# Graph layer, last stage: part of the next chunk's row sums placed between the two node products

## Chip, cores and metric

One NeuronCore of a Trainium2 chip runs the whole program; the other cores are idle. The time is device microseconds (us) of one execution; the figure to be predicted is the median over executions. The profile shown is one execution, seen by the hardware profiler. Five engines run their own instruction streams and meet only through semaphores: PE (TensorE, matrix products), DVE (VectorE), ACT (ScalarE), POOL (GpSimd) and SP (SyncE, which here only starts transfers).

## The reference, cut to what matters

Two graph layers over 3125 nodes of 512 values and 50000 edges sorted by destination. The change is in the second layer:

```python
h = jnp.maximum(_layernorm(x, axis=-1), 0.0)
agg = segment_sum(h[src], dst, num_segments=3125)     # sum of the rows of a node's neighbours
ah = agg / in_deg[:, None]                            # in_deg = max(number of edges, 1)
x = x + h @ W1.T + b1 + ah @ W2.T + b2
```

## The kernel before, in words

The first layer (attention) and the normalisation are done when the last stage begins, about 1290 us into the span; by then the table `h2tab` in memory holds h. The last stage goes through the destination nodes in 25 windows of 125 nodes. The edges of a window make one chunk g of at most 17 x 128 edges (here every window fits one chunk, so there are 25, g = 0 to 24). For each chunk:

- POOL (`gather`, L516) fetches h of the source node of each edge with 17 indirect transfers, one per tile t of 128 edges, into `late_rows[:, b, t, :]`. There are two buffers b, used in turn. The tiles fall in four parts, `PARTS = [(0, 3), (3, 4), (7, 5), (12, 5)]` (first tile, count), each with its own semaphores `rows_in` (landed) and `rows_free` (used up). The list of rows, `idx`, comes from DVE.
- PE sums the rows per node: a product of the one-hot matrix `late_oh` of a tile with the tile's rows, added up in `aggp` in PSUM (L979). A product of two float32 operands goes over PE in two passes. Six tiles, t = 1 and 2 (in part 0) and t = 3 to 6 (in part 1), are instead split into two operands of a faster format: `heads` (the rounded rows, L976) and the tails, the rows less their heads (written back over `late_rows`, L977). ACT makes the heads in `make_heads(n, ...)`: one instruction that rounds all tiles of the part (L754), and then one copy per tile into `copied` in PSUM (L759). There are two `copied` buffers, so the third copy waits for the first tail. DVE makes a tail per copy in `make_tails(n, ...)` (L1483). `HEADED` has the two headed parts, n = 0 (two tiles) and n = 1 (four tiles).
- PE also counts edges per node (`degp`, L970), from `oh_sum`, which DVE makes of the one-hot (`sum_hot`, L1428). DVE divides (`acc`, `rden`, then `win_out`, L1496 to L1502).
- The node product: `product(.., 0, 1)` is h of the window times W1, `product(.., 1, 0)` is the mean `win_out` times W2, both added in the same PSUM tile `wide[b]` (L814, eight matmul records each). I call them product 0 and product 1. Each needs its left operand with columns turned to partitions: PE transposes four blocks (`fin_cols`, L960) into `turn[k]`, and ACT copies them to `ncol[k]` (`fin_turned`, L745), k = 0 for h of the window (`nrow`), k = 1 for `win_out`.
- DVE adds bias and residual (L1516, L1519), SP stores the window (`store_out`, L471), and after the store has landed SP loads `nrow` for a later chunk (`load_rows`, L464), in the program order `load_rows(g+1)`, `load_chunk(g+3)`, `store_out(g)`.

The order on each engine is written out by hand, and each engine takes its instructions strictly in that order. Before the change, one round g is:

- PE: all four parts of chunk g; product 0; transposes of `win_out`; transposes of the next `nrow`; product 1.
- ACT: `make_heads(0)` for g+1; copy of `win_out` columns; copy of `nrow` columns; `make_heads(1)` for g+1.
- DVE: indices for g+2; `acc` to `win_out`; `make_tails(0)` for g+1; decoding and one-hot for g+2 (`next_hot`); `make_tails(1)` for g+1; bias and residual; `sum_hot`.

The rounds for g = 0 to 25 are unrolled; where a step belongs to chunk 25 or later, it stands in a branch on the number of chunks (`given`, L294).

Of the kernel before, what the change touches and what calls it, by code (L numbers as in the profile page):

```python
# [10 lines left out]
def build(nc, io):  # L11
# [4 lines left out]
    F32, F32R, BF16, F16, I32 = mybir.dt.float32, mybir.dt.float32r, mybir.dt.bfloat16, mybir.dt.float16, mybir.dt.int32  # L16
# [11 lines left out]
    CT = 17  # L28
# [20 lines left out]
    with ctx:  # L49
# [19 lines left out]
        late_rows = sb("late_rows", [128, 2, CT, D], F32R)  # L69
# [18 lines left out]
        nrow = node[0:WIN, 0:1024].rearrange("p (b d) -> p b d", b=2)  # L88
# [10 lines left out]
        late_oh = sb("late_oh", [128, 2, CT, WIN], F32R)  # L99
# [16 lines left out]
        oh_sum = junk[:, 0, 0:2 * WIN].rearrange("p (b n) -> p b n", b=2)  # L116
        HEADED = [(1, 2, 0), (3, 4, 1)]
        HEADS = sum(k for _, k, _ in HEADED)
        HEAD_AT = {t: n for n, t in enumerate(t for t0, k, _ in HEADED for t in range(t0, t0 + k))}
# [3 lines left out]
        heads = sb("heads", [128, HEADS, D], F32R)  # L123
# [165 lines left out]
        def given(eng, condition, body):  # L289

            if condition is True:
                body()
            elif condition is not False:
                with eng.If(condition):  # L294
                    body()

        def within(g, count):
            return True if isinstance(g, int) and g < NW else g < count
# [9 lines left out]
        def chunks(eng, count, body):  # L308

            def pair(i):  # L310
                for b in range(2):
                    given(eng, within(i * 2 + b, count), lambda: body(i * 2 + b, b, i))
            rounds(eng, count, pair)
# [251 lines left out]
        def _(act):  # L565
# [175 lines left out]
            def fin_turned(k, n, free):  # L741

                act.wait_ge(s5["turn_ready"], n)
                act.sem_inc(free, 1)
                act.activation(ncol[:, k, :, :], turn[k][:, 0:KC * WIN].rearrange("p (c n) -> p c n", c=KC), ACT.Copy).then_inc(s5["col_ready"], 1)  # L745
# [3 lines left out]
            def make_heads(n, g, b, i):  # L749

                t0, k, part = HEADED[n]
                act.wait_ge(ag["rows_in"][b][part], (i + 1) * PARTS[part][1] * 16)
                act.wait_ge(ag["rows_free"][part], g + 2)
                act.activation(heads[:, HEAD_AT[t0]:HEAD_AT[t0] + k, :], late_rows[:, b, t0:t0 + k, :].bitcast(F32), ACT.Copy)  # L754
                for t in range(t0, t0 + k):
                    m = g * HEADS + HEAD_AT[t]
                    if not isinstance(m, int) or m >= 2:
                        act.wait_ge(tail_made, m - 1)
                    act.activation(copied[HEAD_AT[t] % 2], late_rows[:, b, t, :].bitcast(F32), ACT.Copy).then_inc(head_made, 1)  # L759
# [2 lines left out]

            def fin(g, b, i):
                given(act, within(g + 1, count1), lambda: make_heads(0, g + 1, 1 - b, i + b))
                fin_turned(1, g * 2 + 2, ag["out_free"])
                fin_turned(0, g * 2 + 3, s5["row_free"])
                given(act, within(g + 1, count1), lambda: make_heads(1, g + 1, 1 - b, i + b))
            chunks(act, count1, fin)


        @block.tensor
        def _(pe):
# [184 lines left out]
            def fin_cols(src, k):  # L957

                for c in range(KC):
                    last = pe.transpose(turn[k][:, c * WIN:(c + 1) * WIN], src[:, c * 128:(c + 1) * 128], ident[0:WIN, 0:WIN])  # L960
                last.then_inc(s5["turn_ready"], 1)

            pe.wait_ge(load5[0], 16 * len(ROW_SPLIT))
            fin_cols(nrow[:, 0, :], 0)

            def agg(g, b, i):

                pe.wait_ge(ag["kept"], g + 1)
                pe.wait_ge(ag["acc_free"], g + 1)
                pe.matmul(degp, oh_sum[:, b, :], ones[:, 0:1], start=True, stop=True)  # L970
                for n, (t0, k) in enumerate(PARTS):
                    pe.wait_ge(ag["rows_in"][b][n], (i + 1) * k * 16)
                    for t in range(t0, t0 + k):
                        if t in HEAD_AT:
                            pe.wait_ge(tail_made, g * HEADS + HEAD_AT[t] + 1)
                            pe.matmul(aggp, late_oh[:, b, t, :], heads[:, HEAD_AT[t], :], start=False, stop=False)  # L976
                            last = pe.matmul(aggp, late_oh[:, b, t, :], late_rows[:, b, t, :], start=False, stop=False)  # L977
                        else:
                            last = pe.matmul(aggp, late_oh[:, b, t, :].bitcast(F32), late_rows[:, b, t, :].bitcast(F32), start=t == 0, stop=t == CT - 1)  # L979
                    last.then_inc(ag["acc_ready"] if n == len(PARTS) - 1 else ag["rows_free"][n], 1)  # L980

                pe.wait_ge(s5["sum_free"], g + 1)
                pe.wait_ge(s5["col_ready"], g * 2 + 1)
                product(wide[b][0:WIN, 0:D], 0, 1, stop=False)
                pe.wait_ge(ag["acc_ready"], g + 1)
                pe.sem_inc(ag["rows_free"][len(PARTS) - 1], 1)
                pe.wait_ge(ag["out_ready"], g + 1)
                fin_cols(win_out, 1)
                pe.wait_ge(load5[1 - b], (i + b + 1) * 16 * len(ROW_SPLIT))
                fin_cols(nrow[:, 1 - b, :], 0)  # L990

                pe.wait_ge(s5["col_ready"], g * 2 + 2)
                product(wide[b][0:WIN, 0:D], 1, 0, start=False).then_inc(s5["sum_ready"], 1)
            chunks(pe, count1, agg)

# [2 lines left out]
        def _(dve):  # L998
# [479 lines left out]
            def make_tails(n, g, b):  # L1478

                t0, k, _ = HEADED[n]  # L1480
                for t in range(t0, t0 + k):
                    dve.wait_ge(head_made, g * HEADS + HEAD_AT[t] + 1)
                    dve.tensor_tensor(late_rows[:, b, t, :], copied[HEAD_AT[t] % 2], heads[:, HEAD_AT[t], :].bitcast(F32), ALU.subtract).then_inc(tail_made, 1)  # L1483
# [3 lines left out]
            def agg(g, b, i):  # L1487
                st = Steps(ag["step"], g, 5)
                keep = first_chunk[0:WIN, b, :]

                def next_ids():
                    dve.wait_ge(ag["rows_in"][b][len(PARTS) - 1], (i + 1) * PARTS[-1][1] * 16)
                    row_ids(ag, b, i + 1)
                given(dve, within(g + 2, count1), next_ids)
                dve.wait_ge(ag["acc_ready"], g + 1)
                st.mark(dve.scalar_tensor_tensor(acc[:, :], acc[:, :], keep, aggp, ALU.mult, ALU.add))  # L1496
                st.then(dve.scalar_tensor_tensor(den[:, 0:1], den[:, 0:1], keep, degp, ALU.mult, ALU.add))
                dve.sem_inc(ag["acc_free"], 1)
                st.then(dve.tensor_scalar(rden[:, 0:1], den[:, 0:1], 1.0, None, ALU.max))
                st.then(dve.reciprocal(rden[:, 0:1], rden[:, 0:1]))  # L1500
                dve.wait_ge(ag["out_free"], g + 1)
                st.then(dve.tensor_scalar(win_out[:, :], acc[:, :], rden[:, 0:1], None, ALU.mult))  # L1502
                dve.sem_inc(ag["out_ready"], 1)
                st.end()
                def next_hot():
                    decode(ag, g + 2, b, i + 1, whole_decode=False)
                    dve.wait_ge(ag["decode"], g * 3 + 9)
                    late_hot(g + 2, b)
                given(dve, within(g + 1, count1), lambda: make_tails(0, g + 1, 1 - b))
                given(dve, within(g + 2, count1), next_hot)  # L1510
                given(dve, within(g + 1, count1), lambda: make_tails(1, g + 1, 1 - b))

                w = dve.value_load(chunk_i[0:1, 1, 3, bass.ds(g + LAG, 1)], min_val=0, max_val=NW - 1)
                out = wide[b][0:WIN, 0:D]
                dve.wait_ge(s5["sum_ready"], g + 1)
                dve.tensor_tensor(out, out, last_bias[0], ALU.add).then_inc(s5["step"], 1)  # L1516
                dve.wait_ge(s5["step"], g + 1)
                dve.wait_ge(s5["out_free"], g + 1)
                dve.tensor_tensor(nout[:, b, 0, :], out, x_sb[:, bass.ds(w, 1), :].rearrange("p a d -> p (a d)"), ALU.add).then_inc(s5["out_ready"], 1)  # L1519
                dve.wait_ge(s5["out_ready"], g + 1)  # L1520
                dve.sem_inc(s5["sum_free"], 1)
                given(dve, within(g + 2, count1), lambda: sum_hot(g + 2, b))
# [24 lines left out]
```

## Time and profile before

| | us |
|---|---|
| median of three executions | 1844.64 (1843.34 to 1847.96) |
| the profiled execution, its own time | 1847.4 |
| its span, first to last instruction | 1845.5 |
| busy in the span: PE, DVE, ACT, POOL | 1601.9, 1423.8, 1162.3, 1094.2 |

Times in the trace are microseconds from the start of the span. A timeline row has the start, the time from there to the end of the last merged instruction, engine, line, operation, output and inputs, a count of merged instructions, and in brackets the engine's idle time before it and what ended it. Matmuls overlap in a pipeline, so the start of one to the start of the next tells more than the duration. "PEld" is the load of a matmul's stationary operand, "SPq" a transfer issued by SP.

### The profile page before, as it was taken

Reading aid. Unit: us, or ns where it says so; the run is one execution under the profiler, and the core shown is the slowest. Engines: PE = TensorE matmul, PEld = TensorE weight load, DVE = VectorE, ACT = ScalarE, POOL = GpSimd, SP = SyncE. Lnnn points to the kernel's source line nnn. Section 1 sums busy time; section 2 is a strip of 40 time slices with the busy share of each in tenths; the row PEclk is TensorE's granted clock in tenths of the full one; section 3 lists DMA queues with packets and bytes.
Section 4 is the critical chain, followed back from the end, with each engine's and each line's share of the span. In section 5 each row is a group of like instructions: output and inputs, shape, how many; then the busy total and the mean of one; then the engine's idle time right before and its main releaser. Section 6 shows DMA issues by size and latency. Waiting matters only on the chain.

```text
span 1845.5 us, 24672 instructions
## 1 busy us (share of the span) xinstructions
PE 1601.9 (87%) x5735; PEld 955.4 (52%) x5735; DVE 1423.8 (77%) x2732; ACT 1162.3 (63%) x3986; POOL 1094.2 (59%) x1321
## 2 busy tenths in 40 slices
PE   4999952988889898898888988897799999999998
PEld 2444421666666666666666666443344454444444
DVE  7999896889889888898888987367466666666663
ACT  3655526599999999999999999243333333333331
POOL 0000005778888878788787882011777777777773
PEclk9999975999999999999999999898899999999999
DMA  8222217546566565666646652863778778887774
GB/s 196 72 82 70 70 56 210 169 142 191 143 186 184 162 190 149 188 174 170 191 140 190 173 170 60 191 167 101 223 234 234 233 233 233 237 236 234 233 233 144
DMA packets 133205, 318.10 MB, mean 172 GB/s; under 512 B 41908, under 2 KB 42158, under 8 KB 133044
## 3 DMA queue, kind: packets, MB, share of 16 engines
q0 software_dynamic: 70240, 229.93, 43.3%
q1 hardware_dynamic: 62804, 86.44, 17.0%
q8 instruction: 50, 0.82, 0.2%
q14 instruction: 111, 0.91, 0.2%
HBM read 280.43 MB, written 35.86 MB: 171 GB/s over the span
## 4 chain that ended last, share of the span: by engine, by line
PE 38%; POOL 21%; issue 18%; DVE 17%; DMA 4%; DVEq 1%; ACT 1%; SPq 0%; POOLq 0%; ACTq 0%
POOL late_rows L516 21%; PE wide L814 12%; PE sums L877 11%; PE wide L905 9%; DVE nodes L1380 3%; DMA h2tab<-node 2%; DVE nodes L1326 2%; DVE nodes L1371 1%; PE wide L827 1%; DVE node L1267 1%; PE wide L832 1%; PE wide L809 1%; PE sums L979 1%; DMA nodes<-x 1%; DVE junk L1388 1%
## 5 line engine op out<-in xcount | busy, mean ns | idle before, releaser
L665 ACT ACTIVATE nodes<-arena,nodes 128x64 f32<-128x64 f32 x2840 | 682.8, 332 | 1.1 <-PE sums L877 1.1
L516 POOL DMA_INDIRECT arena<-ktab,idx x425 | 425.9, 1002 | 167.3 <-issue 128.7
L877 PE MATMUL sums<-nodes,oh 128*125 128x260 f32 x1768 | 460.5, 402 | 43.8 <-DVE nodes L1326 43.8
L516 POOL DMA_INDIRECT late_rows<-h2tab,idx x425 | 403.1, 949 | 135.7 <-issue 135.7
L814 PE MATMUL wide<-w_sb,node 128*125 128x512 f32 x1000 | 463.6, 607 | 17.8 <-ACT node L578 9.0
L877 PEld LDWEIGHTS sums<-nodes,oh 128*125 128x125 f32 x1768 | 337.6, 196 | 119.1 <-DVE nodes L1326 55.5
L905 PE MATMUL wide<-q_win,node 125*128 125x512 bf16 x1275 | 312.0, 382 | 5.7 <-issue 5.7
L814 PEld LDWEIGHTS wide<-w_sb,node 128*125 128x125 f32 x1000 | 185.6, 192 | 226.3 <-issue 201.2
L1371 DVE TENSOR_TENSOR nodes<-wide,arena 128x1024 f32<-128x1024 f32 (+1 forms) x225 | 258.5, 1158 | 13.0 <-PE wide L905 12.3
L979 PE MATMUL sums<-late_rows,late_oh 128*125 128x512 f32 x550 | 251.7, 601 | 14.6 <-DMA late_rows<-h2tab,idx 14.6
L1380 DVE TENSOR_REDUCE nodes<-nodes 128x16 f32<-128x1024 f32 (+1 forms) x225 | 256.8, 1151 | 0.0
L540 POOL TENSOR_SCALAR oh<-iota,loc 128x125 f32<-128x125 f32 x425 | 245.9, 593 | 0.8
L754 ACT ACTIVATE heads<-late_rows 128x1024 fp32r<-128x1024 f32 (+1 forms) x50 | 74.2, 1485 | 257.5 <-DMA late_rows<-h2tab,idx 257.5
L905 PEld LDWEIGHTS wide<-q_win,node 125*128 125x128 bf16 x1275 | 178.1, 141 | 96.0 <-issue 10.1
L979 PEld LDWEIGHTS sums<-late_rows,late_oh 128*125 128x125 f32 x550 | 99.9, 188 | 131.8 <-issue 98.9
L522 POOL DMA_DIRECT2D sorted_tab<-arena x2 | 1.2, 608 | 271.5 <-DVE arena L1183 271.5
L1483 DVE TENSOR_TENSOR late_rows<-wide,heads 128x512 fp32r<-128x512 f32 x150 | 96.6, 686 | 30.0 <-ACT wide L759 22.5
L1137 DVE TENSOR_TENSOR arena<-arena 128x256 f32<-128x256 f32 x272 | 112.8, 415 | 0.0
L1136 DVE TENSOR_TENSOR arena<-arena 128x256 f32<-128x256 f32 x272 | 112.5, 414 | 0.0
L1496 DVE SCALAR_TENSOR_TENSOR acc<-acc,first_chunk,sums 125x512 f32<-125x512 f32 x25 | 18.7, 747 | 118.8 <-PE sums L979 118.8
L1428 DVE TENSOR_REDUCE junk<-late_oh 128x125 f32<-128x2125 f32 x25 | 104.3, 4173 | 3.4
L552 POOL DMA_DIRECT2D h2tab<-node x25 | 13.4, 535 | 151.3 <-ACT node L729 148.3
(210 smaller groups left out, 1507.8 us busy)
## 6 DMA issues: line engine op xcount, KB each, us to landing
node<-node_tab SPq DMA_DIRECT2D x27, 531.2 KB
q_win<-qtab SPq DMA_DIRECT2D x26, 336.0 KB
arena<-ktab,idx POOLq DMA_INDIRECT x425, 5.7
late_rows<-h2tab,idx POOLq DMA_INDIRECT x425, 3.9
h2tab<-node POOLq DMA_DIRECT2D x25, 250.0 KB, 2.9
node<-h2tab SPq DMA_DIRECT2D x26, 224.0 KB
qtab<-q_win SPq DMA_DIRECT2D x17, 336.0 KB
nodes<-x SPq DMA_DIRECT2D x5, 1120.0 KB
```

The source lines that it names most:

```text
L516: gp.indirect_dma_start(into[:, b, t, :], None, tab, bass.IndirectOffsetOnAxis(ap=idx[:, b, t:t + 1], axis=0)).then_inc(s["rows_in"][b][PA ...
L540: last = gp.tensor_scalar(oh[:, b, t, :], iota[:, 0:WIN], loc[:, b, t + 1:t + 2], None, ALU.is_equal)
L665: last = act.activation(msgs[:, t, h // HH, h % HH * DH:(h % HH + 1) * DH], rows[:, 1 - b, t, h * DH:(h + 1) * DH], ACT.Copy, scale=den_in ...
L814: last = pe.matmul(out, ncol[:, b, c, :], w_sb[:, w, c, :], start=start and c == 0, stop=stop and c == KC - 1)
L877: last = pe.matmul(halves[:, u, :], oh[:, 1 - b, t, :], rhs[side][:, t, u, :], start=t == 0, stop=t == CT - 1)
L905: last = pe.matmul(wide[n % 2][:, (t - t0) * D:(t - t0 + 1) * D], ohT[:, b, :].rearrange("p (e t) -> p t e", t=CT)[:, t, :], q_win[:, b, p ...
L979: last = pe.matmul(aggp, late_oh[:, b, t, :].bitcast(F32), late_rows[:, b, t, :].bitcast(F32), start=t == 0, stop=t == CT - 1)
L1136: self.made(dve.tensor_tensor(new[:, :, 0, :], old[:, :, 0, :], old[:, :, 1, :], ALU.min))
L1137: self.made(dve.tensor_tensor(new[:, :, 1, :], old[:, :, 0, :], old[:, :, 1, :], ALU.max))
L1371: made.append(st.mark(dve.tensor_tensor(prod[:, n % 3, 0:k * D], wide[n % 2][:, 0:k * D], rows[:, b, t0:t0 + k, :].rearrange("p t d -> p ( ...
L1380: summed.append(st.mark(dve.tensor_reduce(sc[:, :, t0:t0 + k].rearrange("p h t -> p t h"), prod[:, (n - 1) % 3, 0:k * D].rearrange("p (t h ...
L1428: dve.tensor_reduce(oh_sum[:, b, :], late_oh[:, b, :, :].bitcast(F32).rearrange("p t n -> p n t"), AX.X, ALU.add).then_inc(ag["kept"], 1)
```

## The change

PE sums parts 0 and 1 of chunk 0 ahead of the rounds. In round g it then does: parts 2 and 3 of chunk g; product 0; transposes of the next `nrow`; part 0 of chunk g+1; transposes of `win_out`; part 1 of chunk g+1; product 1. ACT turns its order round to match: heads 0, `nrow` columns, heads 1, `win_out` columns. DVE makes both sets of tails ahead of `next_hot`. The counts that `col_ready` is waited for follow the new order.

```diff
             def fin(g, b, i):
                 given(act, within(g + 1, count1), lambda: make_heads(0, g + 1, 1 - b, i + b))
-                fin_turned(1, g * 2 + 2, ag["out_free"])
-                fin_turned(0, g * 2 + 3, s5["row_free"])
+                fin_turned(0, g * 2 + 2, s5["row_free"])
                 given(act, within(g + 1, count1), lambda: make_heads(1, g + 1, 1 - b, i + b))
+                fin_turned(1, g * 2 + 3, ag["out_free"])
...
+            def sum_part(n, g, b, i):
+
+                t0, k = PARTS[n]
+                if n == 0:
+                    pe.wait_ge(ag["kept"], g + 1)
+                    pe.wait_ge(ag["acc_free"], g + 1)
+                    pe.matmul(degp, oh_sum[:, b, :], ones[:, 0:1], start=True, stop=True)
+                pe.wait_ge(ag["rows_in"][b][n], (i + 1) * k * 16)
+                for t in range(t0, t0 + k):
+                    if t in HEAD_AT:
+                        pe.wait_ge(tail_made, g * HEADS + HEAD_AT[t] + 1)
+                        pe.matmul(aggp, late_oh[:, b, t, :], heads[:, HEAD_AT[t], :], start=False, stop=False)
+                        last = pe.matmul(aggp, late_oh[:, b, t, :], late_rows[:, b, t, :], start=False, stop=False)
+                    else:
+                        last = pe.matmul(aggp, late_oh[:, b, t, :].bitcast(F32), late_rows[:, b, t, :].bitcast(F32), start=t == 0, stop=t == CT - 1)
+                last.then_inc(ag["acc_ready"] if n == len(PARTS) - 1 else ag["rows_free"][n], 1)
+            for n in range(2):
+                sum_part(n, 0, 0, 0)
+
             def agg(g, b, i):
...
+                for n in range(2, len(PARTS)):
+                    sum_part(n, g, b, i)
 
                 pe.wait_ge(s5["sum_free"], g + 1)
                 pe.wait_ge(s5["col_ready"], g * 2 + 1)
                 product(wide[b][0:WIN, 0:D], 0, 1, stop=False)
                 pe.wait_ge(ag["acc_ready"], g + 1)
                 pe.sem_inc(ag["rows_free"][len(PARTS) - 1], 1)
+                pe.wait_ge(load5[1 - b], (i + b + 1) * 16 * len(ROW_SPLIT))
+                fin_cols(nrow[:, 1 - b, :], 0)
+                given(pe, within(g + 1, count1), lambda: sum_part(0, g + 1, 1 - b, i + b))
                 pe.wait_ge(ag["out_ready"], g + 1)
                 fin_cols(win_out, 1)
-                pe.wait_ge(load5[1 - b], (i + b + 1) * 16 * len(ROW_SPLIT))
-                fin_cols(nrow[:, 1 - b, :], 0)
-
-                pe.wait_ge(s5["col_ready"], g * 2 + 2)
+                given(pe, within(g + 1, count1), lambda: sum_part(1, g + 1, 1 - b, i + b))
+
+                pe.wait_ge(s5["col_ready"], g * 2 + 3)
                 product(wide[b][0:WIN, 0:D], 1, 0, start=False).then_inc(s5["sum_ready"], 1)
...
-                given(dve, within(g + 1, count1), lambda: make_tails(0, g + 1, 1 - b))
+                def next_tails():
+                    for n in range(len(HEADED)):
+                        make_tails(n, g + 1, 1 - b)
+                given(dve, within(g + 1, count1), next_tails)
                 given(dve, within(g + 2, count1), next_hot)
-                given(dve, within(g + 1, count1), lambda: make_tails(1, g + 1, 1 - b))
```

## Rows read from the trace of the kernel before

**Rows 1.** The page's chain that ended last, shares by line.
```profile
POOL late_rows L516 21%; PE wide L814 12%; PE sums L877 11%; PE wide L905 9%; DVE nodes L1380 3%; DMA h2tab<-node 2%; DVE nodes L1326 2%; DVE nodes L1371 1%; PE wide L827 1%; DVE node L1267 1%; PE wide L832 1%; PE wide L809 1%; PE sums L979 1%; DMA nodes<-x 1%; DVE junk L1388 1%
```

**Rows 2.** Stretch of four chunks: PE, PEld, DVE, ACT, POOL busy; granted clock, DMA.
```profile
1664.00:1749.00 85.00, 81.68 (x237) 40.83 (x236) 55.30 (x75) 28.54 (x40) 64.29 (x69) 1.00 0.80 234
```

**Rows 3.** POOL's waits in the last stage: us in total, times, longest.
```profile
POOL late_rows L516 <- issue: 135.7, 425, 6.5
```

**Rows 4.** Timeline of the last stage: the first and the last of 425 gathers.
```profile
1290.22 1.02 POOL L516 DMA_INDIRECT late_rows<-h2tab,idx  x1 [6.46 <-issue]
...
1821.60 0.95 POOL L516 DMA_INDIRECT late_rows<-h2tab,idx  x1 [0.30 <-issue]
```

**Rows 5.** Chain in order of time, end of the stage: start, us, what.
```profile
1800.32 5.42 DMA late_rows<-h2tab,idx
...
1822.54 8.58 PE sums L979 x20
```

**Rows 6.** Timeline: product 0 of the first and of the last chunk.
```profile
1318.39 3.60 PE L814 MATMUL wide<-w_sb,node 128*125 128x512 f32 x8
...
1830.95 3.60 PE L814 MATMUL wide<-w_sb,node 128*125 128x512 f32 x8
```

**Rows 7.** Timeline of one chunk, from its product 0 to the next sums.
```profile
1660.04 3.60 PE L814 MATMUL wide<-w_sb,node 128*125 128x512 f32 x8
...
1662.70 1.29 DVE L1483 TENSOR_TENSOR late_rows<-wide,heads 128x512 fp32r<-128x512 f32 x2 [0.24 <-DVE win_out L1502]
...
1663.47 0.59 PE L960 MATMUL wide<-ident,win_out 125*128 125x125 f32 x4
...
1663.90 0.59 PE L960 MATMUL wide<-ident,node 125*128 125x125 f32 x4
...
1664.19 1.07 ACT L745 ACTIVATE node<-wide 128x500 f32<-128x500 f32 x2 [3.49 <-PE wide L960]
...
1664.83 3.70 PE L814 MATMUL wide<-w_sb,node 128*125 128x512 f32 x8 [0.34 <-ACT node L745]
...
1665.14 1.91 ACT L754 ACTIVATE heads<-late_rows 128x2048 fp32r<-128x2048 f32 x1
...
1667.58 2.65 DVE L1483 TENSOR_TENSOR late_rows<-wide,heads 128x512 fp32r<-128x512 f32 x4 [0.49 <-ACT wide L759]
...
1669.67 0.39 PE L977 MATMUL sums<-late_rows,late_oh 128*125 128x512 f32 x1
...
1669.90 0.39 PE L976 MATMUL sums<-heads,late_oh 128*125 128x512 f32 x1
```

**Rows 8.** Timeline of the first chunk: heads 1, and PE waiting for its tails.
```profile
1301.44 1.91 ACT L754 ACTIVATE heads<-late_rows 128x2048 fp32r<-128x2048 f32 x1 [2.42 <-DMA late_rows<-h2tab,idx]
...
1304.71 0.76 PE L976 MATMUL sums<-heads,late_oh 128*125 128x512 f32 x1 [3.54 <-DVE late_rows L1483]
```

**Rows 9.** Timeline of the end: the last residual add and the last store.
```profile
1839.48 0.70 DVE L1516 TENSOR_TENSOR wide<-wide,junk 125x512 f32<-125x512 f32 x1 [6.10 <-PE wide L814]
...
1841.25 0.93 SPq L471 DMA_DIRECT2D out<-node  x2
```

**Rows 10.** Timeline, SP's store and load: stage start, and one chunk.
```profile
1289.30 2.82 SPq L464 DMA_DIRECT2D node<-h2tab  x4
...
1292.31 1.07 PE L960 MATMUL wide<-ident,node 125*128 125x125 f32 x4 [14.18 <-DMA node<-h2tab]
...
1651.54 0.94 SPq L471 DMA_DIRECT2D out<-node  x2
...
1656.65 0.91 SPq L464 DMA_DIRECT2D node<-h2tab  x2
```

**Rows 11.** DMA issues, 1483 to 1840 us: count, KB, median us to landing.
```profile
late_rows<-h2tab,idx POOLq DMA_INDIRECT x271, 3.9
```

**Rows 12.** PE's branches at L294: ns min/median/max, first and last start.
```profile
L294 PEldq COMPARE_BRANCH  x2: 341/362/383, 1133.7 to 1835.8; - x2
```

**Rows 13.** A stretch of the attention stage, columns as in group 2.
```profile
500.00:600.00 100.00, 89.14 (x399) 64.88 (x396) 88.62 (x159) 94.83 (x397) 83.03 (x106) 0.97 0.61 171
```

More of the change, by code:

```diff
@@ L964, in _ @@
             fin_cols(nrow[:, 0, :], 0)
-            def agg(g, b, i):
[L968 to L980, printed above, removed]
+            def sum_part(n, g, b, i):
[15 more added lines that the diff above has]
+                sum_part(n, 0, 0, 0)
+            def agg(g, b, i):
+                for n in range(2, len(PARTS)):
+                    sum_part(n, g, b, i)
                 pe.wait_ge(s5["sum_free"], g + 1)
```

## The prediction

> **What bounds the kernel now.** I read the page's chain first: its largest line is POOL's gathers, L516, with 21% of the span [rows 1], and all of it lies in the last stage. Then the stretches. Over four chunks of that stage PE is busy 81.7 of 85 us, POOL 64.3, DVE 55.3, ACT 28.5, and the granted clock is 1.00 [rows 2]. By busy time PE would be the bound. POOL's waits say otherwise: in 425 gathers it waited 135.7 us, all of it "issue", so never for a buffer or an index [rows 3]. From the first to the last gather 1821.60 - 1290.22 = 531.4 us pass, 1.253 us each, 21.31 us for the 17 of a chunk [rows 4]. Product 0 of the first and last chunk start 512.56 us apart, 21.36 us per chunk [rows 6]: PE moves at POOL's pace. In the ordered chain the gather of 1800.32 lands 5.42 us later and releases the sums of chunk 23; from there PE leads to the end [rows 5].
>
> So there are two clocks: POOL at 21.31, and whatever the other engines need for a round, at present a little less. The change reorders only the second. A faster round cannot show, as rows still come at POOL's pace; a slower one shows 24 times over.
>
> **What PE could save.** Now PE transposes eight blocks from 1663.47 on, four in 0.43 us, and starts product 1 at 1664.83 [rows 7]: 1.36 us, of which 0.86 is transposing and 0.50 is waiting for ACT's copy. The change fills this 0.50 with sums. Were PE alone the bound, that would be 24 x 0.50 = 12 us. The last gather starts at 1821.60 and cannot start sooner [rows 4]; the two parts of chunk 24 that follow take 8.58 from 1822.54, the second of them from 1822.54 + 4.29 = 1826.8, while that gather lands at about 1827.0 if it takes the 5.42 us of the one a chunk before [rows 5]. There is nothing to catch there.
>
> **The new round, step by step.** I follow it from the start T of the transposes of `nrow`, which now come straight after product 0.
>
> - ACT can copy the `nrow` columns 0.72 us after the transposes start (1663.47 to 1664.19), and the next ACT instruction starts half the distance of two copies later, (1665.14 - 1664.19)/2 = 0.48 [rows 7]. `make_heads(1)` stands behind this copy on ACT now, and ACT goes strictly in order: heads start at H = T + 1.20. (Heads 0 and their tails are earlier work: the tails are made at 1662.70 to 1663.99, half a microsecond past T [rows 7].)
> - Heads 1, four copies and four tails: tails run from 1667.58 to 1670.23, heads from 1665.14, so the last tail is done at H + 5.09 [rows 7]. DVE was free ahead of them: it waited 0.49 for ACT there [rows 7]. Nothing in the change shortens this piece. Before, PE came to these sums after product 1, and product 1 was its cover. Now PE must use them ahead of product 1.
> - PE's reaction: in the first chunk PE waited for just these tails, and its first head matmul started 3.27 us after the heads [rows 8]; the first tail is done at 2.44 + 0.66 = 3.10 [rows 7], so 0.17 later. The last head matmul starts at H + 5.26, its tail matmul 0.23 later and product 1 another 0.23 later (the step from 1669.67 to 1669.90 [rows 7]): H + 5.72. ACT's copy of the `win_out` columns, now behind the four copies, is done by about H + 5, just hidden.
> - Product 1 is eight steps, like product 0, whose eight take 1663.47 - 1660.04 = 3.43 [rows 7]. Parts 2 and 3 take 8.58 [rows 5]. Product 0, 3.43, and T comes again.
>
> Sum: 1.20 + 5.72 + 3.43 + 8.58 + 3.43 = 22.36 us. POOL's 21.31 no longer sets the pace; the loop through ACT and DVE does. PE works through everything else in the meantime: part 0 and both transposes are done by about T + 2.8, then PE stands until the first tail at T + 4.5 and is fed a tile every 0.66, where it needs 0.46. 24 rounds take 536.6 in place of 512.56: **+24.1 us**.
>
> The rest costs little. Matmuls, heads, tails and transfers are the same in number. The buffers of parts 0 and 1 come free half a round earlier, but POOL never waited for them [rows 3]. SP may load `nrow` earlier by its semaphore, but in SP's order that load stands behind the store of the former window, so nothing starts earlier. `next_hot` comes later on DVE, behind tails that wait for ACT, with bias, residual and `sum_hot` behind it; DVE is busy 65% [rows 2], and what waits for it is a round away: cover enough, and without it each microsecond would add 24. At the start, chunk 0 has the same order as before: nothing.
>
> The end: in the last chunk `win_out` is transposed and copied behind `nrow`. ACT's copy would cost 0.48; two branches not taken lie on PE now, 0.36 each [rows 12], the first ahead of the `win_out` transposes. The copy can start at T + 0.43 + 0.36 + 0.72 = 1.51 instead of T + 0.72: +0.8 (from 0.5 to 1.5, if both branches show).
>
> Together +24.9 us. The profiled execution took 1847.4 (span 1845.5), so 1872.3 for it; the median of the runs is 2.8 below it: **1869.5**. The pieces are read to about 0.1, the reaction to 0.1 more, so 0.2 per round or 5 us: 1864 to 1875 for this case.
>
> **Rivals.**
>
> *POOL keeps the pace (not slower).* If the way from T to product 1 is 5.9 us, not 6.92, the round stays under 21.36 and all is hidden: 1844.64 + 0.8 = 1845.4. For it: POOL's steady pace. Against: 5.09 of the 6.92 is one measured piece. It decides from 1.0 us saved on. 10%.
>
> *The `nrow` load comes too late.* Product 1 now ends later, so DVE's add, the store and the load behind it do too, while PE wants `nrow` earlier. From T: product 1 starts at 6.92 and is done 3.70 later [rows 7]; add to store 1.77 [rows 9]; store to load 5.11 [rows 10]; sum 17.5, plus the landing. The steady landing is not shown; below it lies 3.0 (issue 1289.30, used 1292.31, with hardly a gather under way), above it 7.25 (issue 1656.65, used without a wait at 1663.90) [rows 7, 10]. The nearest rows are the gathers, 3.9 [rows 11], and the store that SP saw landed after 5.11; I take 4.5, so 22.0, just under 22.36. From 4.86 on it decides: at 5.11 the round is 22.6 and the time 1875.5, at 7.25 it is 24.75 and 1927. 15%, mostly near the lower figure.
>
> *The clock drops.* PE now waits about 2.4 of 22.4 us, busy some 89%. In the attention stage, busy 89.1 of 100, the granted clock was 0.97 [rows 13] against 1.00 here. That is 6% of the time at 1.2 GHz, half speed; of the 15.4 us of the round that go at PE's speed 3% or 0.5 us is lost, 24 x 0.5 = 11: 1880.5. The Trainium skill, in "TensorE: Matmul & The Clock Gate" (the HAM clock gate), says that the slow clock is the default and that activity lifts it; the rows of the two stages fit that. Against: the waits here are short and spread. 7%.
>
> *PE is the bound after all.* If the gathers could move up with PE, the 0.50 us would count: 1844.64 - 12 + 0.8 = 1833. The Trainium skill, in "Perfetto Trace Analysis" (Identifying the Most-Contended Engine), takes the engine with the highest occupancy as the one to relieve, though it warns that matmul busy time misleads; by the busy column that would be PE. POOL's waits, all of them issue [rows 3], speak against it. 3%.
>
> **How the numbers follow.** Forecast case 65%, late `nrow` 15%, clock 7%, POOL's pace 10%, PE 3%. About 0.3% (5.5 us) is what a measurement here can tell from no change. Slower: 65 + 15 + 7, and 1 for a POOL case that just fails, 0.88; same: 0.09; faster: 0.03. The range runs from 1856, a round half a microsecond shorter than summed, to 1890, where the clock or a late load adds to it; below it are the two cases of 1845 and 1833, above it a load far slower than its nearest rows.
>
> **What the profile after would show.** Product 0 every 22.3 to 22.5 us. PE stands ahead of part 1's first head matmul with DVE's tail (L1483) as releaser, some 1.7 us a round, and not for ACT's column copy any more. ACT's heads 1 start 1.2 us after the `nrow` transposes in each round. PE never waits for gathers after the first rounds, as rows lie ready; the lag grows by a microsecond a round, and in the later rounds POOL waits for the first time, for indices. If PE's transposes of `nrow` wait for the load instead, the second rival is right; if the granted clock falls under 1.00, the third. A round of 21.3 us with PE still waiting for gathers would prove the forecast wrong, and so would heads 1 that start ahead of the `nrow` copy.

## The result, and the profile after

| | before | after |
|---|---|---|
| median, us | 1843.15 (1839.38 to 1847.96, 10 runs) | 1882.08 (1873.67 to 1889.90, 9 runs) |
| profiled execution, own time (span) | 1847.4 (1845.5) | 1901.19 (1899.4) |
| granted clock over the span (1.00 is 2.4 GHz), profiled execution | 0.957 | 0.939 |

The changed kernel is slower by 38.9 us, a ratio of 1.0212 with a 95% interval of 1.0190 to 1.0234. The profiled execution of the changed kernel is slower than its own median by 19 us. The clock goes with it: the execution of the median time has 0.951 over the span, the fastest one 0.957.

First, PE in the early part of the stage, from the timeline of the kernel after.

```profile
1409.68 3.60 PE L814 MATMUL wide<-w_sb,node 128*125 128x512 f32 x8
...
1413.12 0.59 PE L960 MATMUL wide<-ident,node 125*128 125x125 f32 x4
...
1417.58 0.47 PE L977 MATMUL sums<-heads,late_oh 128*125 128x512 f32 x1 [1.44 <-DVE late_rows L1493]
...
1420.02 3.59 PE L814 MATMUL wide<-w_sb,node 128*125 128x512 f32 x8
...
1432.03 3.60 PE L814 MATMUL wide<-w_sb,node 128*125 128x512 f32 x8
```

Product 0 starts at 1409.68 and again at 1432.03: a round of 22.35 us, where the sum of the prediction was 22.36. From the transposes of `nrow` (1413.12) to product 1 (1420.02) it is 6.90 us, summed 6.92. In between PE stands 1.44 us for the first tail of part 1, released by DVE (some 1.7 was foretold); the 0.34 us for ACT's column copy [rows 7] is gone. The waits of the whole stage say the same.

```profile
PE sums L977 <- DVE late_rows L1493: 38.1, 26, 3.3
PE wide L960 <- DMA node<-h2tab: 15.4, 3, 13.9
...
POOL late_rows L516 <- DVE idx L1264: 34.2, 12, 3.2
```

26 waits for tails, 38.1 us; in the later rounds POOL waits for indices, 12 times, which it never did before [rows 3]. Second, a round further on, from the timeline of the same kernel.

```profile
1601.08 0.59 PE L960 MATMUL wide<-ident,node 125*128 125x125 f32 x4
...
1602.28 1.91 ACT L754 ACTIVATE heads<-late_rows 128x2048 fp32r<-128x2048 f32 x1
...
1605.54 0.47 PE L977 MATMUL sums<-heads,late_oh 128*125 128x512 f32 x1 [1.44 <-DVE late_rows L1493]
...
1608.42 4.69 PE L814 MATMUL wide<-w_sb,node 128*125 128x512 f32 x8
...
1612.95 8.75 PE L980 MATMUL sums<-late_rows,late_oh 128*125 128x512 f32 x20
...
1621.54 3.60 PE L814 MATMUL wide<-w_sb,node 128*125 128x512 f32 x8
...
1645.43 1.88 PE L814 MATMUL wide<-w_sb,node 128*125 128x512 f32 x4
```

Heads start 1.20 us after the transposes and PE waits 1.44 us, as early on. But product 1 starts 6.14 us after the heads in place of 5.72, and its eight steps take 1612.95 - 1608.42 = 4.53 us in place of 3.43. The round has 23.89 us (1621.54 to 1645.43), 1.53 more than 22.36. The stretches show the clock at these times (columns as in group 2).

```profile
1320.00:1408.00 88.00, 80.67 (x234) 38.89 (x233) 54.77 (x73) 28.66 (x40) 66.44 (x71) 1.00 0.78 230
...
1579.00:1664.00 85.00, 79.14 (x212) 38.72 (x211) 49.92 (x68) 27.12 (x39) 58.35 (x63) 0.92 0.71 209
...
1601.10:1608.40 7.30, 5.84 (x25) 3.76 (x24) 3.97 (x9) 6.37 (x9) 5.48 (x7) 0.92 0.75 224
1608.40:1613.00 4.60, 4.60 (x10) 1.99 (x9) 1.91 (x1) 0.69 (x2) 3.38 (x5) 0.76 0.72 214
1613.00:1621.50 8.50, 8.50 (x21) 3.71 (x20) 5.64 (x4) 0.00 (x0) 4.64 (x6) 1.00 0.69 206
```

The granted clock is 1.00 in the early rounds, 0.92 later. Within the round it falls after the wait, during the last sums of part 1, is 0.76 over product 1 (a mixture of 1.2 and 2.4 GHz), and 1.00 again over parts 2 and 3. I call this a fall of the clock. That it is the cause of the longer round is tested in experiment 1. The first to the last product 0 of the stage lie 565.9 us apart, 53.4 more than before. Of these, 24 x 0.99 = 23.8 come from rounds of 22.35 instead of 21.36; the last 18 rounds are 1.53 us longer still, 27.5; and two early rounds lose 0.7 and 1.2 us to something else, seen in the timeline here.

```profile
1356.48 0.93 SPq L471 DMA_DIRECT2D out<-node  x2
...
1361.96 0.91 SPq L464 DMA_DIRECT2D node<-h2tab  x2
...
1367.22 0.65 PE L960 MATMUL wide<-ident,node 125*128 125x125 f32 x4 [0.53 <-DMA node<-h2tab]
```

The load of `nrow` is issued at 1361.96, and PE waits for it until 1367.22: 5.26 us, where the prediction took 4.5 for the landing. The load itself left 5.48 us after the store (1356.48), where the prediction took the 5.11 of one chunk [rows 10]. At the very end, transposes to product 1 take 1.84 us in place of 1.35 to 1.36: +0.5.

```profile
1887.79 0.59 PE L960 MATMUL wide<-ident,node 125*128 125x125 f32 x4
...
1889.63 3.70 PE L814 MATMUL wide<-w_sb,node 128*125 128x512 f32 x8 [0.82 <-ACT node L745]
```

### The profile page after: what moved, and what is told of

Same layout as the page of the kernel before. It is cut to its first block, busy times and chain, and to the rows that moved or that the text cites. A ratio compares the mean times of both kernels' runs of the same rounds, so it can differ in the third digit from the quotient of the medians.

```text
span 1899.4 us, 24673 instructions
## 1 busy us (share of the span) xinstructions
PE 1639.5 (86%) x5735; PEld 966.9 (51%) x5735; DVE 1420.9 (75%) x2732; ACT 1161.1 (61%) x3986; POOL 1092.6 (58%) x1321
## 4 chain that ended last, share of the span: by engine, by line
PE 53%; DVE 16%; issue 15%; POOL 7%; DMA 4%; ACT 3%; DVEq 1%; SPq 0%; POOLq 0%; ACTq 0%
PE wide L814 18%; PE sums L877 12%; PE wide L905 9%; PE sums L980 7%; POOL late_rows L516 7%; DVE nodes L1390 2%; DMA h2tab<-node 2%; ACT heads L754 2%; DVE nodes L1336 2%; PE sums L977 1%; PE sums L978 1%; DVE nodes L1381 1%; PE wide L827 1%; DMA w_sb<-Wk 1%; PE wide L832 1%
## 5 line engine op out<-in xcount | busy, mean ns | idle before, releaser
L814 PE MATMUL wide<-w_sb,node 128*125 128x512 f32 x1000 | 478.3, 623 | 14.1 <-ACT node L578 13.2
L814 PEld LDWEIGHTS wide<-w_sb,node 128*125 128x125 f32 x1000 | 197.1, 201 | 231.7 <-issue 211.2
L745 ACT ACTIVATE node<-wide 128x500 f32<-128x500 f32 x51 | 29.4, 579 | 355.0 <-PE wide L960 338.9
L977 PE MATMUL sums<-heads,late_oh 128*125 128x512 f32 x150 | 82.4, 549 | 38.8 <-DVE late_rows L1493 38.1
L1147 DVE TENSOR_TENSOR arena<-arena 128x256 f32<-128x256 f32 x272 | 114.7, 422 | 0.0
L1146 DVE TENSOR_TENSOR arena<-arena 128x256 f32<-128x256 f32 x272 | 114.5, 421 | 0.0
```

The source lines that it names most:

```text
L814: last = pe.matmul(out, ncol[:, b, c, :], w_sb[:, w, c, :], start=start and c == 0, stop=stop and c == KC - 1)
L1146: self.made(dve.tensor_tensor(new[:, :, 0, :], old[:, :, 0, :], old[:, :, 1, :], ALU.min))
L1147: self.made(dve.tensor_tensor(new[:, :, 1, :], old[:, :, 0, :], old[:, :, 1, :], ALU.max))
```

## The experiments

Each kernel is compared with the kernel before on its own chip (medians of before 1845.6 to 1847.1 us there), so the ratios are what is compared.

| | kernel | median, us | ratio to before (95%) |
|---|---|---|---|
| 1 | change, wait filled with products | 1872.95 | 1.0137 (1.0120 to 1.0155) |
| 2 | change, heads 1 ahead of the `nrow` copy | 1847.24 | 1.0000 (0.9990 to 1.0011) |
| 3 | part 0 alone moved | 1881.90 | 1.0177 (1.0157 to 1.0198) |
| 4 | before, with the new order of DVE | 1845.84 | 0.9993 (0.9981 to 1.0004) |
| 5 | as 3, `nrow` loaded sooner | 1848.25 | 1.0016 (1.0003 to 1.0029) |
| 6 | change, 0.43 us more work in the loop | 1885.56 | 1.0203 (1.0176 to 1.0230) |
| 7 | as 1, 0.43 us more work in the loop | 1881.74 | 1.0197 (1.0174 to 1.0221) |
| 8 | change, wait filled by a third | 1874.64 | 1.0141 (1.0124 to 1.0159) |
| 9 | the change once more | 1893.76 | 1.0254 (1.0240 to 1.0268) |

**1. The wait filled.**

```diff
-                given(pe, within(g + 1, count1), lambda: sum_part(1, g + 1, 1 - b, i + b))
+                def fill_and_sum():
+                    pe.wait_ge(s5["sum_free"], g + 2)
+                    pe.matmul(wide[1 - b][0:WIN, 0:D], ident[:, 0:WIN], w_sb[:, 1, 0, :], start=True, stop=True)
+                    pe.matmul(wide[1 - b][0:WIN, 0:256], ident[:, 0:WIN], w_sb[:, 1, 1, 0:256], start=True, stop=True)
+                    sum_part(1, g + 1, 1 - b, i + b)
+                given(pe, within(g + 1, count1), fill_and_sum)
```

> The changed kernel with two extra float32 products (512 and 256 columns, six steps of 0.215 us, about 1.29 us) on PE just ahead of part 1 of the next chunk, into the PSUM tile that the next product 0 overwrites; nothing reads them. They fit into the 1.44 us for which PE waits there for the first tail. Theory A (the loop through ACT and DVE costs 22.36 us a round, and the rest of the loss is PE's clock, which falls because PE waits in each round): the clock stays at 1.00 in the stage, rounds are 22.36 and not 23.89, the time is about 1843 + 25 = 1868. Theory B (the extra 1.5 us of the later rounds is something else, such as transfers or PSUM traffic, and the clock only accompanies it): rounds stay at 23.9 or get longer by the added work, 1882 or more.

Timeline of a late round of the filled kernel:

```profile
1654.59 3.60 PE L814 MATMUL wide<-w_sb,node 128*125 128x512 f32 x8
...
1660.88 1.02 PE L1002 MATMUL wide<-w_sb,ident 128*125 128x512 f32 x2
...
1676.93 3.60 PE L814 MATMUL wide<-w_sb,node 128*125 128x512 f32 x8
```

A late stretch of it (columns as in group 2):

```profile
1749.00:1834.00 85.00, 84.25 (x243) 40.93 (x242) 53.09 (x69) 27.33 (x39) 59.70 (x63) 1.00 0.76 223
```

And its waits of PE for tails over the stage:

```profile
PE sums L977 <- DVE late_rows L1498: 4.9, 13, 2.8
```

Theory A holds. More products made the kernel faster: the clock stays at 1.00, the round is 22.34 also late in the stage (1654.59 to 1676.93), and the ratio 1.0137 is that of 25 us in 1843. Theory B falls: with still more work on PE the extra 1.5 us of the later rounds is gone. What the change costs above this is the clock.

**2. Heads 1 ahead of the `nrow` copy on ACT.**

```diff
-                fin_turned(0, g * 2 + 2, s5["row_free"])
                 given(act, within(g + 1, count1), lambda: make_heads(1, g + 1, 1 - b, i + b))
+                fin_turned(0, g * 2 + 2, s5["row_free"])
                 fin_turned(1, g * 2 + 3, ag["out_free"])
```

> The changed kernel with one swap on ACT: heads 1 ahead of the copy of the nrow columns, which nothing needs before the next round's product 0. Theory A (heads 1 behind the nrow copy close a loop of 22.36 us): the loop is cut, heads 1 start when their rows have landed, rounds go back to POOL's 21.3 us, PE waits for tails at most at the start, the time is 1843 to 1847. Theory C (any sums of part 1 ahead of product 1 cost this, as tails take 5.1 us after their rows): rounds stay near 22.4 or above, 1868 to 1882.

Its timeline:

```profile
1639.27 3.60 PE L814 MATMUL wide<-w_sb,node 128*125 128x512 f32 x8
...
1642.85 1.91 ACT L754 ACTIVATE heads<-late_rows 128x2048 fp32r<-128x2048 f32 x1 [2.81 <-DMA late_rows<-h2tab,idx]
...
1646.12 0.47 PE L977 MATMUL sums<-heads,late_oh 128*125 128x512 f32 x1 [0.41 <-DVE late_rows L1493]
...
1660.58 3.60 PE L814 MATMUL wide<-w_sb,node 128*125 128x512 f32 x8
```

POOL's waits in it:

```profile
POOL late_rows L516 <- issue: 133.7, 418, 6.6
POOL late_rows L516 <- DVE idx L1264: 2.1, 7, 0.3
```

Theory A holds, C falls. Heads now wait for their rows (2.81 us, released by a gather) and not for PE's transposes; the round shown is 21.31 us, and the first and the last product 0 start at 1317.35 and 1831.04, 21.40 us a round. POOL goes from gather to gather nearly without a wait, so this is its pace, and all of the loss is gone. The position of one ACT instruction closed the loop. The kernel isn't faster than before, either: the 0.50 us that PE no longer waits for columns buys nothing. PE now stands for tails instead, whose heads wait for the gathered rows (0.41 us in this round).

**3. Part 0 alone between the products.**

```diff
                 fin_turned(0, g * 2 + 2, s5["row_free"])
-                given(act, within(g + 1, count1), lambda: make_heads(1, g + 1, 1 - b, i + b))
                 fin_turned(1, g * 2 + 3, ag["out_free"])
+                given(act, within(g + 1, count1), lambda: make_heads(1, g + 1, 1 - b, i + b))
...
-                given(pe, within(g + 1, count1), lambda: sum_part(1, g + 1, 1 - b, i + b))
                 pe.wait_ge(s5["col_ready"], g * 2 + 3)
                 product(wide[b][0:WIN, 0:D], 1, 0, start=False).then_inc(s5["sum_ready"], 1)
+                given(pe, within(g + 1, count1), lambda: sum_part(1, g + 1, 1 - b, i + b))
```

> One part of the change: only part 0 of the next chunk is summed between the two products, part 1 comes after product 1, and ACT copies both sets of columns ahead of heads 1. From the start T of the nrow transposes: part 0 and the win_out transposes from T + 2.3, ACT's copy and product 1 at T + 3.7, heads 1 at T + 3.5, last tail T + 8.6, last sum of part 1 at T + 9.2, parts 2 and 3 8.6, product 0 3.4: 21.2 us, just under POOL's 21.3. Theory A: as before within 0.3%, 1840 to 1848, clock 1.00. Theory D (splitting the sums over two rounds costs by itself, through PSUM, branches or the order of the nrow transposes): a loss of 10 us or more is left.

My expectation missed: 1.0177. PE's waits for `nrow` over the stage:

```profile
PE wide L960 <- DMA node<-h2tab: 42.8, 18, 14.1
```

One round in its timeline:

```profile
1601.93 0.65 PE L960 MATMUL wide<-ident,node 125*128 125x125 f32 x4 [2.62 <-DMA node<-h2tab]
...
1616.52 0.93 SPq L471 DMA_DIRECT2D out<-node  x2
...
1621.21 0.91 SPq L464 DMA_DIRECT2D node<-h2tab  x2
```

PE waits for `nrow` 18 times, 42.8 us (14.1 of it at the start of the stage). Here heads 1 come late, DVE makes the one-hot behind their tails and only then the bias; the store leaves 14.6 us after the transposes (1601.93 to 1616.52), the load 4.7 later. This is the second rival of the prediction, at work in another kernel. Experiment 5 tests it. The clock fell in it too: it is 0.98 in five of the six stretches between 1320 and 1834 us, so a part of the loss is the clock's.

**4. DVE's part of the change, in the kernel before.**

```diff
-                given(dve, within(g + 1, count1), lambda: make_tails(0, g + 1, 1 - b))
+                given(dve, within(g + 1, count1), next_tails)
                 given(dve, within(g + 2, count1), next_hot)
-                given(dve, within(g + 1, count1), lambda: make_tails(1, g + 1, 1 - b))
```

> The kernel before with the DVE part of the change alone: both sets of tails ahead of the one-hot of the next chunk. DVE then waits for heads 1 with the one-hot (3.2 us) behind them, so bias, residual, store and the count of edges come about 3.5 us later in the round, where DVE has some 4.5 us of idle time. Theory A: no change, 1840 to 1848. Theory E (the late one-hot on DVE is what costs): a loss of 10 us or more, with PE waiting for the count or for acc.

PE's waits for `nrow` in it:

```profile
PE wide L960 <- DMA node<-h2tab: 18.0, 5, 14.3
```

Theory A: 0.9993, no difference. DVE's order costs nothing while the loop through ACT is open. It does make the `nrow` load later: besides the wait at the start, PE waits for it four times here, 3.7 us in all, which the kernel before never does; the slack under POOL's pace hides that.

**5. As 3, with `nrow` loaded ahead of the wait for the former store.** The wait for the landing moves from the end of `store_out` into a function `stored_out`, which is called one round later, behind the load.

```diff
                 load_rows(g + 1, 1 - b)
+                if isinstance(g, int) and 0 < g < NW:
+                    stored_out(g - 1)
                 given(sp, within(g + 3, count1), lambda: load_chunk(1, ag, g + 3, 1 - b))
                 store_out(g, b)
+                if not isinstance(g, int) or g >= NW - 1:
+                    stored_out(g)
```

> The kernel with only part 0 moved, which lost 35 us, with one change on SP: the load of the next nrow no longer stands behind the landing of the former window's store; the wait for that landing comes right behind the load. Theory F (its loss is the nrow load: DVE adds the bias behind the tails and the one-hot, the store follows the add, the load follows the store's landing, and PE waits for the load): PE's waits for that load, 18 and 42.8 us in all there, go, rounds are 21.2 to 21.4 us, the time is that of the kernel before within 0.3%. Theory D (splitting the sums over two rounds costs by itself): 10 us or more of the loss stays.

PE's waits for `nrow` in it:

```profile
PE wide L966 <- DMA node<-h2tab: 15.2, 4, 14.1
```

Theory F holds: 1.1 us of waits are left besides the 14.1 at the start, and the kernel is within 0.3% of the one before. Splitting the sums over two rounds costs at most that by itself, and theory D falls.

**6 and 7. A little more work in the loop,** without and with the wait filled.

```diff
                 pe.wait_ge(s5["col_ready"], g * 2 + 1)
+                pe.matmul(wide[b][0:WIN, 0:256], ident[:, 0:WIN], w_sb[:, 1, 1, 0:256], start=True, stop=True)
                 product(wide[b][0:WIN, 0:D], 0, 1, stop=False)
```

> The changed kernel with one extra float32 product of 256 columns (0.43 us) on PE just ahead of product 0 in every round; product 0 overwrites what it writes. Theory G (once the clock falls in every round, the rounds keep step with these falls, so that added work is made up by a shorter slow stretch inside the round): the later rounds stay at 23.89 us, the time at about 1.021 times the kernel before. Theory H (each round loses a fixed 1.5 us to the clock on top of its own length): rounds of 24.3, 10 us more, about 1.027 times.

> The same extra 0.43 us ahead of product 0, in the kernel whose wait for the first tail is filled with products and whose clock stayed at 1.00. Product 0 stands in the loop, so both theories expect rounds of 22.35 + 0.43 = 22.78 us and 24 x 0.43 = 10 us more than that kernel, about 1.019 times the kernel before. If the rounds grow by less, product 0 isn't in the loop that sets the pace, and the sum of the prediction has a wrong member.

Kernel 7 did as expected: 1.0197, 0.0060 above kernel 1, so 11 us for the 10 summed; product 0 is a member of the loop. Kernel 6 fell between both its theories. A late round in its timeline:

```profile
1663.87 3.60 PE L814 MATMUL wide<-w_sb,node 128*125 128x512 f32 x8
...
1671.77 0.47 PE L977 MATMUL sums<-heads,late_oh 128*125 128x512 f32 x1 [1.44 <-DVE late_rows L1494]
...
1686.65 3.60 PE L814 MATMUL wide<-w_sb,node 128*125 128x512 f32 x8
```

A late stretch of it:

```profile
1749.00:1834.00 85.00, 79.11 (x235) 39.42 (x234) 51.75 (x74) 27.46 (x39) 60.01 (x64) 1.00 0.74 220
```

Its rounds are 22.78 us, but for three early ones, neither 23.89 nor 24.3, and the clock is 1.00 in this stretch with the full wait of 1.44 us still in every round (over 1310 to 1408 us, with the first of the three, it is 0.98). So the wait alone doesn't make the clock fall. Why it hardly falls here isn't shown: the added product makes the round longer and gives PE more work at once. The added work took the place of what the clock had cost: the ratio, 1.0203, can't be told from the changed kernel's 1.0212, nor from kernel 7's 1.0197, so where the clock hardly falls, filling the wait won nothing.

**8 and 9. A third of the filling, and the change once more.** Kernel 8 is kernel 1 without the larger of its two products; kernel 9 is the changed kernel itself.

> The changed kernel with only the smaller of the two filling products (256 columns, 0.43 us) in PE's wait for the first tail, so about 1.0 us of the 1.44 us of waiting is left in each round, at an unchanged round of 22.36 us. Theory K (the clock falls by how long PE stands in a round): with 1.0 us of standing there are far fewer falls, the time is 1.014 to 1.017 times the kernel before, near the filled kernel's 1.0137. Theory L (the falls come from the length of the rounds alone: 22.36 us lets them recur, 22.78 did not): as the changed kernel, near 1.021.

> The changed kernel itself, for comparison with the half-filled one on the same chip and as a second profile. If the falls of the clock are a matter of when in the stage they set in, this profile has another number of rounds of 23.89 us than the 18 of the first, the rest of 22.36 us, and its time lies between 1.0137 and 1.03 times the kernel before, at about 1.5 us for each such round.

PE's waits for tails over the stage in kernel 8:

```profile
PE sums L977 <- DVE late_rows L1497: 27.6, 26, 2.7
```

A late stretch of kernel 8:

```profile
1749.00:1834.00 85.00, 80.86 (x239) 39.76 (x238) 54.36 (x72) 28.21 (x40) 62.10 (x66) 1.00 0.76 222
```

Two stretches of kernel 9, with and without falls:

```profile
1412.00:1647.00 235.00, 220.22 (x590) 107.17 (x590) 137.18 (x184) 70.86 (x100) 166.53 (x176) 0.93 0.75 219
1694.00:1828.00 134.00, 125.12 (x361) 60.87 (x360) 83.57 (x115) 42.33 (x60) 97.22 (x103) 1.00 0.76 224
```

Theory K: with 0.43 us of the wait filled, at the same round of 22.35 us, the ratio is 1.0141, within the interval of the wholly filled kernel. Theory L, that the length of the rounds alone decides, falls. Theory K fits, but isn't shown: the filling shortens the wait and adds a product at once, and kernel 6, with the same product elsewhere and the whole wait, had hardly a fall either. Kernel 9 has 13 rounds of 23.9 to 24.0 us, eleven of them between 1408 and 1671, and goes back to 22.35 in between with the clock at 1.00, though PE still waits 1.44 us in each round. Reckoned from kernel 1's ratio, 1845.6 x 1.0137 + 13 x 1.53 = 1890.8; its profiled execution took 1892.4.

No version beats the kernel before: 2, 4 and 5 equal it within 0.3%.

## Why the prediction was right, and where it was not

- **POOL's pace bounds the kernel before, so nothing can be won:** right. Kernel 2 has the moved sums without the loop and runs at 21.40 us a round and a ratio of 1.0000. The rival that PE is the bound, by the highest occupancy, falls with it.
- **The loop from the `nrow` transposes through ACT's heads, DVE's tails and PE to the next round, 22.36 us:** right in each member; 22.35 measured at full clock, 23.8 us of loss against the 24.1 summed. Kernel 2 shows that the place of heads 1 behind the `nrow` copy closes it, kernel 7 that product 0 is in it.
- **The other moves cost nothing:** right in the time for DVE (kernel 4, which does make the `nrow` load later) and to 0.3% for the split of the sums (kernel 5).
- **The end, +0.8:** +0.5. The `win_out` transposes follow those of `nrow` after 0.43 us (1888.22), and the last wait ends with ACT's copy: neither branch shows.
- **The clock: the step that failed.** The forecast took the granted clock at 1.00 for all rounds and held the fall at 7%, "against: the waits here are short and spread". With a wait of 1.44 us in each round it fell in part of the rounds. Each such round cost 1.53 us; 18 of 24 in the profiled execution, fewer in the median one: 38.9 measured, less the 25 of the filled kernel, leaves some 14 us. The price put on it, 11 us, came near by luck: it was half a microsecond in every round, read off PE's busy share in another stage, where the runs have 1.53 us in some rounds and nothing in the others, 27.5 us in the profiled execution. The busy share doesn't tell the clock here: 79.14 of 85 us with 0.92 granted in the changed kernel, 79.11 of 85 with 1.00 in kernel 6. The chance, 7%, was too low. The median, 1882.08, lies within the range, but beyond the 1864 to 1875 that I gave the forecast case; the range holds it because it was stretched for these rivals.
- **The late `nrow` load:** it was put beside the forecast as a rival, and came in part: two rounds, 1.9 us. The landing in the round shown was 5.26 us, not 4.5, beyond the 4.86 from which it decides, and the store before it took 5.48, not 5.11. Both rivals came in one execution; the prediction adds each to the forecast by itself and has no case with both.

What stays open is when the falls set in. In the profiled execution the first rounds wait 1.44 us at full clock, and from the seventh on every round has a fall; in kernel 9 they come, go and come back; in kernel 6, with rounds of 22.78 us and the same wait, the profile shows none in these late stretches. The runs show that filling the wait, wholly or by a third, keeps the clock up (kernels 1 and 8), and that the same wait in the same round can go with either clock (kernel 9). Whether the shorter wait or the added products do it, and what decides in one execution, wasn't settled.

## What to carry to other kernels

Before filling a gap on a busy engine, ask whether another engine's pace, here POOL's gathers that never wait, would hide the gain; and then add up the new round along the instructions that each engine must take in order: work moved ahead of a product brings all its producers into the loop, and one instruction ahead of the producer in a queue (here a column copy ahead of the heads) sets the pace. Add rivals that can come together instead of choosing between them. Where a change leaves PE waiting in every round, the clock can be a term of the sum.

## What the runs showed of the hardware

- Adding products to PE made a kernel faster: 1.29 us of unused products a round took the ratio from 1.0212 to 1.0137. The clock fell after a wait of 1.44 us in a round of 22.35, while PE took sums at the pace of DVE's tails. The Trainium skill, in "TensorE: Matmul & The Clock Gate" (A second HAM failure mode: psum-queue depth-cycling), tells of a kernel in which short idle times between groups of matmuls, often repeated, made the clock swing between its two levels. The trace here agrees: 1.44 us of waiting in a round, 0.76 granted over the product behind it, in 18 of 24 rounds of the profiled execution.
- Executions of the changed kernel now differ together with the granted clock: from 1873.7 us at a granted clock of 0.957 to 1901.2 at 0.939, where the kernel before stays within 1839.4 to 1848.0.
- When rounds with a fall follow one another, they all take the same 23.89 us, to 0.01 us over a dozen rounds in a row, though the rounds without one take 22.35.
- The same 250 KB load from SP took from issue to use 3.0 us at the start of the stage [rows 10] and 5.26 us under the full stream of gathers, in rounds in which PE waited for it; the rounds without a wait don't show it.
